# Packed parameters, a planar image, two batches in an order of their own, and late routing, in a fused image-and-text transformer layer

### What does this kernel compute?

```python
g = relu(x @ ccm + ccm_bias - shifts) ...           # colour matrix, curve of 16 points, 1x1 conv, clip
h = concatenate([tok(x), txt], axis=1)              # (8, 384, 256)
n = layernorm(h)
c_kv = n @ W_DKV                                    # 64 wide
k, v, q = c_kv @ W_UK, c_kv @ W_UV, n @ W_UQ        # 16 heads of 16
h = h + softmax(causal(q k^T / 4)) v @ W_O
n = layernorm(h)
scores = softmax(n @ router_w); top 2 of 8 experts per token
for k in 0, 1: each expert takes its first 384 tokens (in order), gelu(xe @ w1[e]) @ w2[e],
               scattered back, times the token's weight
h = h + sum over k + bias
```

### Which lines change?

On the host side the inputs are laid out anew: the six parameter tensors and the bias become one vector, the five matrices one tensor of 128 rows (W_DKV padded to 128 columns, W_UK and W_UV to 128 rows with zeros), and the image goes to (batch, partition, channel, row, column).

- SyncE loads the vector, the matrices in two parts, and then image 2, the first empty rows, batch 0's spills half by half, with each half's stacks loaded behind its six spills. ScalarE loads image 0, batch 0's text, image 1, the other text.
- The loop starts at -1. Ahead of it each engine has batch 0's preparation and batch 1's up to the transposed tokens, in an order of their own: VectorE copies batch 0's keys and one half of its tokens, ScalarE the queries and the other half. Batch 1's twelve query and key steps stand in turn -1, in four banks.
- `ckvT` has 128 partitions, the latents are 128 columns wide, and keys and values are projected from all 128 rows.
- The last routing: at n = 16 TensorE puts `contexts_back` ahead of batch 6's `router`; batch 6's and 7's logits and ranks lie in `s_bank`; batch 7's second `project` has a bank of its own and follows the first at n = 16; its two `rows_back` have a bank each. VectorE does batch 6's `weigh` and `place` at n = 17 behind batch 7's normalised rows and its bias add, which was GpSimd's.
- `send` goes by choice first, tile second; the second choices of batch 7 have a semaphore of their own. GpSimd no longer waits for the DMAs at the end of front; SyncE does in experts, ahead of the rows. The wait for the stores goes to GpSimd's first scatter.
- `turning(count)`: spare matmuls of 128 x 128 on the identity, whose result nobody reads, 60 and 40 at the start, 10, 20, 60, 40 and 220 in and after turn 16.

```diff
-        ckvT = buf("ckvT", [LAT, T])
+        ckvT = buf("ckvT", [P, T])
...
-        xin = [wr[q][:, 0:IT * W * CH].rearrange("p (j w c) -> p j w c", j=IT, c=CH) for q in range(2)]
+        xin = [wr[q][:, 0:CH * IT * W].rearrange("p (c j w) -> p c j w", j=IT, c=CH) for q in range(2)]
...
+        def project_bank(b, k):
+            return s_bank[:, 2, :] if b == B - 1 and k else M[0]
...
+        EARLY_ORDER = (((0, 0), (1, 0), (2, 0), (0, 1), (1, 1), (3, 0), (0, 2), (1, 2), (2, 1), (3, 1), (2, 2), (3, 2)),
+                       tuple((k, i) for i in range(3) for k in range(4)))
+        EARLY_BANKS = (("s0", "s1", "s2", "t0"), (1, "C", "t0", "t1"))
...
+            sp.dma_start(prm[:, :], rows_to_all(params, NPRM)).then_inc(prm_in, 16)
+            sp.dma_start(mat[:, 0:MAT_WO], mats[:, 0:MAT_WO]).then_inc(mats_in, 16)
+            sp.dma_start(mat[:, MAT_WO:NMAT], mats[:, MAT_WO:NMAT]).then_inc(rest_in, 16)
+            load_x(2)
+            for i in range(2):
+                empty_rows(i)
+            for half in range(2):
+                for i in range(3):
+                    spill(0, 2 * half, (i,))
+                    spill(0, 2 * half + 1, (i,))
+                load_stack(0, half)
...
-            for q in range(2):
-                pool.wait_ge(sent[q], 16 * (B // 2) * NT * TOPK)
...
+            def turning(count):
+
+                for _ in range(count):
+                    pe.matmul(t_bank[:, 1, 0:P], ident_b[:, :], ident_b[:, :], start=True, stop=True)
+
             pe.wait_ge(consts, 5)
             pe.wait_ge(masks, 6)
-            pe.wait_ge(mats_in, 16 * NMAT)
+            pe.wait_ge(relu_done, 1)
+            turning(60)
+            for c in range(KC):
+                tokens_back(0, c, c)
+            pe.wait_ge(mats_in, 16)
             pe.wait_ge(prepared, 1)
+            latents(0, "C")
+            for k, stage in EARLY_ORDER[0]:
+                query_key(0, k, stage)
+            for i in range(2):
+                token_values(0, i, i)
+            turning(40)
+            for c in range(KC):
+                tokens_back(1, c, c)
...
-                        if routed:
+                        if routed and n < OVER:
                             router(b - 2)
                         if prev:
-                            contexts_back(n - 1, 1, routed)
+                            contexts_back(n - 1, 1, routed and n < OVER)
+                        if routed and n >= OVER:
+                            router(b - 2)
...
+                        if p == 3 and n == OVER:
+                            project(b - 1, 1)
+                            ranks(b - 2)
+                            turning(60)
...
+                        if n == LAST - 2 and p == 1:
+                            turning(40)
+                        if n == LAST - 2 and p == 3:
+                            turning(220)
...
+            for i in range(6):
+                colours(0, i)
+            dve.wait_ge(mats_in, 16)
+            dve.tensor_scalar(uq, uq, float(SCALE), None, ALU.mult).then_inc(prepared, 1)
+            curve(0)
+            curve_rest(0)
+            norms(0)
+            variances(0)
+            colours(1, 0)
+            scaled(0)
+            tokens_back(0, 1, 1)
+            for i, (k, stage) in enumerate(kk for kk in EARLY_ORDER[0] if kk[0] % 2):
+                if i < 3:
+                    colours(1, i + 1)
+                keys(0, k, stage)
...
+                        if p == 1 and n == OVER + 1:
+                            keep_ranks(b - 2)
                         if p == 2 and live(b - 1):
                             scaled2(b - 1)
+                        if p == 2 and b - 1 == B - 1:
+                            last_residual(b - 1)
+                        if p == 2 and n == OVER + 1:
+                            weigh(b - 2)
+                            place(b - 2)
...
-            for u in range(2):
+            sp.wait_ge(sent[0], 16 * (B // 2) * NT * TOPK)
+            sp.wait_ge(sent[1], 16 * ((B // 2) * NT * TOPK - NT))
+            load_rows(0)
+            sp.wait_ge(sent_last, 16 * NT)
+            for u in range(1, NX):
                 load_rows(u)
             for i in range(2):
                 load_weights(1, i)
-            for u in range(2, NX):
-                load_rows(u)
```

More of the change, by code:

```diff
@@ L112, in front @@
     NG = 2
[L113 removed]
+    FIRST, LAST = -1, 2 * B + 4
     def live(b):
@@ L220, in front @@
         mats_in = sem("mats_in")
-        text_in = sem("text_in")
+        rest_in = sem("rest_in")
+        text_in = [sem(f"text_in{i}") for i in range(2)]
         x_in = [sem(f"x_in{q}") for q in range(2)]
@@ L280, in front @@
         res_done = sem("res_done")
-        res_out = sem("res_out")
-        sent = [sem(f"sent{q}") for q in range(2)]
+        res_last = sem("res_last")
         C = banks[1]
+        OVER = 2 * B
         M = [banks[0], t_bank[:, 2, :]]
@@ L479, in _ @@
                     if b == 1:
-                        pool.wait_ge(mats_in, 16 * NMAT)
-                    if live(b - 1):
+                        pool.wait_ge(prm_in, 16)
+                    if live(b - 1) and b < B:
                         residual(b - 1)
-            for q in range(2):
-                pool.wait_ge(sent[q], 16 * (B // 2) * NT * TOPK)
         @block.tensor
@@ L495, in scores @@
                     pe.wait_ge(stack_in[half], 16 * NL * (b + 1))
+                if m == 0 and grp == 0:
+                    for i in range(3):
+                        release(f"s{i}")
                 if m:
@@ L680, in _ @@
                     if p == 3:
-                        routed = not odd and live(b - 2)
+                        routed = not odd and live(b - 2) and n != OVER
                         if routed:
@@ L696, in _ @@
                         scores(n + 1, p, 1)
-                    if odd and p and live(b + 2) and b + 2:
+                    if odd and p and late(b + 2):
                         query_key(b + 2, p - 1, 2)
-                    if not odd and p == 0 and live(b + 1) and b + 1:
+                    if not odd and p == 0 and late(b + 1):
                         query_key(b + 1, 3, 2)
@@ L835, in gates @@
                 act.activation(expd[:, :, :], shifted[:, :, :], ACT.Exp).then_inc(gate_exp, 1)
+            for d in range(CH):
+                colours(0, d)
+            for c in range(CH):
+                relus(0, c)
+            for d in range(CH):
+                colours(1, d)
+            tokens_back(0, 0, 0)
+            latents(0, "C")
+            for k, stage in EARLY_ORDER[0]:
+                if k % 2 == 0:
+                    query_key(0, k, stage)
+            for i in range(2):
+                token_values(0, i, i)
+            for c in range(CH):
+                relus(1, c)
+            for c in range(KC):
+                tokens_back(1, c, c)
             for n in range(FIRST, LAST):
@@ L1116, in _ @@
                               ALU.mult).then_inc(shifts_made, 1)
-            dve.wait_ge(mats_in, 16 * NMAT)
-            dve.tensor_scalar(uq[:, :, :], uq[:, :, :], float(SCALE), None, ALU.mult).then_inc(prepared, 1)
+            for i in range(6):
[13 more added lines that the diff above has]
+                keys(0, k, stage)
+            for i in range(4, 6):
+                colours(1, i)
+            curve(1)
+            curve_rest(1)
+            norms(1)
+            variances(1)
+            scaled(1)
             for n in range(FIRST, LAST):
@@ L1169, in _ @@
                             scaled(b + 2)
-                        if n == FIRST + 1 and p == 3:
-                            for i in range(4):
-                                colours(1, i)
                         if p == 3 and live(b - 1):
-                            residual(b - 1, 0, 0)
+                            residual(b - 1, 0)
+                        if p == 3 and n == OVER:
+                            residual(b - 1, 1)
 def s_region(bank, j, i):
```

350 lines of the change are left out of this document (201 added, 149 removed).

### Where does the old version spend its time?

How to read it: one execution, slowest core, us unless ns; L and a number is a source line. 1 busy time by engine, 2 the same in 40 slices (tenths; PEclk the granted TensorE clock), 3 DMA queues, 4 the chain that set the end, 5 groups by cost and what they waited for, 6 DMA issues and landing times. The chain is left out here.

```text
span 764.3 us, 13676 instructions
## 1 busy us (share of the span) xinstructions
PE 647.1 (85%) x5136; PEld 519.2 (68%) x5136; DVE 418.7 (55%) x1003; ACT 388.5 (51%) x806; POOL 306.5 (40%) x393
## 2 busy tenths in 40 slices
PE   0447889999999989899998505999999999999993
PEld 0123555666666656666675305999999999999992
DVE  5524847687787887866674433544444444444320
ACT  2333658585665748556465005554455445445540
POOL 4100000010310404022044344978888888887233
PEclk9977989999989999999999556999999999999997
DMA  5157846656280634619211114344444444542113
GB/s 185 42 124 198 224 102 155 177 137 164 72 222 17 173 64 114 137 51 254 60 64 41 49 65 139 112 97 97 104 105 102 100 113 124 130 99 43 21 21 41
DMA packets 59410, 82.90 MB, mean 108 GB/s; under 512 B 6480, under 2 KB 50650, under 8 KB 59344
## 3 DMA queue, kind: packets, MB, share of 16 engines
q1 hardware_dynamic: 46912, 66.72, 31.4%
q0 software_dynamic: 9216, 12.41, 9.9%
q10 hardware_dynamic: 3216, 2.89, 1.2%
HBM read 50.30 MB, written 31.78 MB: 107 GB/s over the span
## 5 line engine op out<-in xcount | busy, mean ns | idle before, releaser
L1385 DVE TENSOR_TENSOR hl<-h,hh 128x384 fp32r<-128x384 f32 x128 | 103.6, 809 | 156.1 <-ACT h L1342 155.8
L920 DVE TENSOR_REDUCE mx<-s_bank 128x2 f32<-128x256 f32 (+2 forms) x192 | 124.0, 684 | 68.1 <-PE s_bank L504 67.8
L1339 ACT ACTIVATE hh<-t_bank 128x384 fp32r<-128x384 f32 x128 | 63.0, 492 | 133.4 <-PE t_bank L1427 131.1
L762 ACT ACTIVATE pt<-t_bank 128x512 f32<-128x512 f32 x128 | 76.3, 597 | 72.6 <-PE t_bank L525 72.0
L1308 POOL DMA_INDIRECT out<-yo,xr x48 | 74.8, 1558 | 72.2 <-ACT yo L1350 62.4
L1298 POOL TENSOR_TENSOR wl<-wr,wh 128x256 fp32r<-128x256 f32 x112 | 94.6, 877 | 1.2
L524 PE MATMUL t_bank<-qs,ks 98*128 98x384 bf16 (+2 forms) x384 | 87.1, 279 | 3.4 <-DMA qs<-mT 2.6
L1427 PE MATMUL t_bank<-xh,wh 128*128 128x384 f32 x256 | 87.0, 340 | 0.0
L1427 PE MATMUL t_bank<-xl,wh 128*128 128x384 f32 x256 | 86.5, 338 | 0.0
L1427 PE MATMUL t_bank<-xh,wl 128*128 128x384 f32 x256 | 86.4, 337 | 0.0
L503 PE MATMUL s_bank<-ks,qs 96*128 96x128 bf16 (+2 forms) x384 | 82.1, 282 | 4.7 <-DMA ks<-qk_scratch 4.1
(11 more groups left out here) (159 smaller groups left out, 1491.3 us busy)
## 6 DMA issues: line engine op xcount, KB each, us to landing
wr<-in_L_ffn_w SPq DMA_DIRECT2D x16, 1024.0 KB, 5.9
qk_scratch<-part SPq DMA_DIRECT2D x96, 96.0 KB
slot_rows<-empty SPq DMA_DIRECT2D x6, 1040.0 KB, 8.7
xr<-slot_rows SPq DMA_DIRECT2D x16, 390.0 KB, 3.3
wr<-in_x SPq DMA_DIRECT2D x7, 768.0 KB, 7.0
qs<-qk_scratch SPq DMA_DIRECT2D x16, 288.0 KB, 4.7
ks<-qk_scratch SPq DMA_DIRECT2D x16, 288.0 KB, 5.5
qs<-qk_scratch SPq DMA_DIRECT2D x16, 192.0 KB, 4.8
```

Source lines behind the costliest of these rows:

```text
L762: ins = act.activation(pt[:, p, unit // 2, 0:AT[1]], bank, ACT.Exp)
L920: ins = dve.tensor_reduce(mx[:, p // 2, j, 2 * (p % 2):2 * (p % 2) + 2], pair_region(s_bank, j), AX_X, ALU.max)
L1339: act.activation(hh[:, f, :], h_banks[f % NH], ACT.Gelu_apprx_tanh)
L1385: dve.tensor_tensor(hl[:, f, :], h[f % 2][:, :], hh[:, f, :].bitcast(F32), ALU.subtract).then_inc(hl_done, 1)
```

### How fast was the old version?

| | |
|---|---|
| median of 3 runs | 764.49 us (763.65 to 765.76) |
| the profiled execution | 766.04 us, span of its trace 764.3 us |
| TensorE busy | 647.1 us (85% of the span), mean granted clock 0.937 |
| VectorE, ScalarE, GpSimd busy | 418.7, 388.5, 306.5 us |

### Faster or slower?

Change in run time: -3.4%.

The changed kernel takes 737.66 us (median of 9 runs, 735.74 to 741.61), against 764.26 for the kernel before on the same chip: a ratio of 0.9655, 95% interval 0.9633 to 0.9677. The forecast was 734.0, with 718 to 749 as its range. The profiled execution took 739.88, with a span of 738.0.

What follows compares the result with a forecast made beforehand. The prediction saw TensorE nearly full in attention turns and experts, starved at the start and before the experts. Span 764.3 less 20.0 (start), 2.0 (turns), 8.7 (tail) gave 733.6, as median 733.8; range 718 to 749.

Steps and rivals of the forecast that it cites:

- (f): Turn in which only scores run: 16.5 us instead of 22.3, mostly ScalarE's copies, a gain of 5.8 (bounds 13 and 22).
- (d): Tokens to stack load: 6.2 us less by fewer projections at the upper level, 3.3 by fewer spills; load begins at 34.7.
- (a): Arrival of inputs at the start: fewer loads bring the first colour at 8.3 instead of 12.30, 4.0 us off.
- (b): Scaling of the query matrix moves behind VectorE's colour sums, which begin 1.7 us sooner after the colours, at 10.1.
- a possible delay by SyncE's 1.1 MB: Parameters and matrices loaded beside the image delay it towards 10.8 us; the sum would end 3.3 higher, at 737.
- (c): Colour sums to tokens: planar image makes six sums save 0.9 us; batch 0's tokens at 21.4, 6.2 earlier.
- The rival of the low clock: Clock stays low in spite of spare matmuls, at the start and in the tail: 757 us; chance 0.08.
- (e): Stack load itself stays 8.6 us, turn 0's scores from 43.3; batch 1's tokens at 41 to 43, just covered.
- Turn 0: Turn after the score-only one, DMA engines at 0.98: coming sooner after the same bytes, it gives 1.5 us back.
- Turns: Attention turns: 2.0 us gained from what full depth might save in clock (bounds 2 lost, 9 gained).
- Tail: Last contexts to experts: twelve row DMAs in a row, landing wait moved to SyncE; 8.7 us (3 lost, 12 gained).
- signs named ahead: Expected trace marks, among them first query projection in 1.5 us, first score at 43 to 44, hidden matmuls about 439.

Runs made afterwards that it cites:

- Experiment 8: Changed kernel with parameters and matrices loaded in parts again, six loads on SyncE's queue and seven on ScalarE's: 744.23 us, ratio 0.9737 to the kernel before.
- experiment 1: Changed kernel with all spare matmuls left out, at the start and in the tail: 740.19 us, ratio 0.9682 to the kernel before.
- experiment 7: Changed kernel with 110 and 130 spare matmuls at the start instead of 60 and 40: 734.25 us, ratio 0.9619 to the kernel before.
- experiment 10: Changed kernel with batch 2's colours ahead of the score-only turn and four pieces of empty rows two turns later: 731.50 us, ratio 0.9584 to the kernel before.
- experiment 12: Changed kernel with early batch 2 colours, 110 and 130 spare matmuls at the start, later empty rows, and spare matmuls ahead of the experts: 727.21 us, ratio 0.9529.
- experiment 6: Changed kernel with ScalarE making batch 2's three colours ahead of the score-only turn: 737.93 us, ratio 0.9657 to the kernel before.
- experiment 9: Changed kernel with the last four of six pieces of empty rows written two turns later: 740.14 us, ratio 0.9691 to the kernel before.
- experiment 4: Changed kernel with latents, keys and values computed on 64 rows or columns again instead of 128: 738.65 us, ratio 0.9661 to the kernel before.

### Why was the prediction right, and where it was not?

The side was right, and so was where the gain lay: the start and the tail gave it, the turns little. The step that missed most is (f); (d) missed too, and some of the rest agreed by luck.

- **(a), (b) arrival:** first colour at 8.71 for 8.3, sums at 9.55 for 10.1. The image landed no later than 7.41, 6.6 us behind its issue at 0.78, as the earlier trace rows had it for a first load. That the first colour agrees is luck: the landing was 0.9 earlier than forecast, and behind it stood a table load of 1.28 us that the sum left out; in the kernel before it ran from 9.00, while the parameters were still on their way. The Trainium skill, "DMA: Bandwidth & Descriptors", section "Issuing engines are not separate DMA queues", has it that loads started from different engines run on the same 16 DMA engines and interleave. The forecast had taken from that a possible delay by SyncE's 1.1 MB; none showed here, 6.6 us against 6.5. Experiment 8 puts the arrival as a whole at 6 to 7 us.
- **(c) tokens:** 21.20 for 21.4. Planar sums 754 ns for 751.
- **(d) stack load:** 35.93 for 34.7. The sixty spare matmuls brought the upper level (the granted clock rises at 16.6, and the transposes take 0.55 for 0.88 without them) but didn't hold it: they end 2.87 us ahead of the tokens, the clock falls at 23.4, and latents and the first query take 2.35 and 2.37 where the forecast had 1.5. The rival of the low clock was right so far. Another 1.2 went into the spill that was slow to issue (experiment 1). Without spare matmuls the load begins at the same time, with 110 at 33.26 (experiment 7).
- **(e) first score:** 44.96 for 43.3. It waits for the stacks, as forecast. The last of the six loads was issued at 39.09 and took 5.8 us to land, at 44.87 (below; KB, us from issue to landing); in each of the thirteen profiles the first score comes 0.09 behind that landing. So (e) carries on the 1.2 of (d) and adds 0.4 for a longer load, 9.0 for 8.6. Batch 1's tokens, at 41.84 within the forecast 41 to 43, were covered: their transposes were done by 43.44. But TensorE had waited for them 5.62 us, the granted clock had fallen at 40.5, and so it entered the next turn at the lower level.

```profile
ks<-qk_scratch SPq DMA_DIRECT2D x1, 96.0 KB, 5.8
```

- **(f) score-only turn:** 20.3 for 16.5, inside the bounds but the largest error. Both explanations are shown, at 3.0 and 3.5 us: without the wait for the colours it takes 17.3 (experiment 10, where the clock rose late, as here, and the empty rows were moved), without the lower level 16.8 (experiment 7), without either 14.3 (experiment 12). The sum had put both at nothing: TensorE's entry at the lower level, and that VectorE's maxima stand behind a sum that waits for ScalarE's row.
- **Turn 0:** I added 1.5 for crowding, 23.3. The profile has 20.5, but the kernels that leave it alone have 23.2 in the middle. The number stands, the one profile was lucky. By the medians of experiments 6, 9 and 10 the empty rows matter only once the colours are early.
- **Turns:** 1.4 for 2.0. The reason I gave for a possible gain, full depth, takes away the dip of the earlier trace rows and gains no time, as others come (experiment 4). Which other part gives the 1.4 was not tried.
- **Tail:** 7.9 for 8.7. First row DMA 15.57 behind the last contexts for 15.3, twelve in a row 1.28 apart, TensorE ready at 431.5 (32.5 behind, for 31.3), the experts' start at the lower level, as forecast. The drain took 5.0 for 4.2 in this execution and 4.2 in most others, which would make it 8.7.

The gain of span was forecast as 20.0 + 2.0 + 8.7 = 30.7 and was 17.3 + 1.4 + 7.9 - 0.3 = 26.3; of the 4.4 between, (f) is 3.8 and (d) with (e) 1.7, against 2.8 better in turn 0, which was luck; turns, tail and experts make up the rest. Of the signs named ahead, the first query projection (2.37 for 1.5), the first score (44.96 for 43 to 44), the first exponential (65.3 for near 60) and the hidden matmuls (442.8 for 439) were off.

### What carries over to other kernels?

Spare matmuls pay only where they reach up to the work that they are for: a row that ended 2.9 us early raised the level, lost it again in the gap and moved the first score by nothing; two rows longer by 50 and 90 matmuls left no such gap, brought the first exponential 6.3 us earlier in the profile and lowered the median by some 3. Ask of a wait that looks long whether it ended last: TensorE idled 5.62 us for tokens, but the stacks landed 1.4 behind the transposes of those tokens. When a stage is moved into a stretch that was idle, list for every engine what now stands ahead of the releasing instruction in its queue; here a colour behind a row of copies held two other engines. An edit without effect alone can be the other half of a gain: moving the empty rows did nothing until the colours were early, and then the two gave 5 to 6.

### What did the runs show of the hardware?

The granted clock and the durations can disagree early in a trace. Without spare matmuls the stretch from 20 to 25 us reads a clock of 1.00, while the latents that begin in it take 2.90 us, against 1.53 at the upper level in experiment 7; the record's first change of level stands at 27.5 (timeline and stretches of experiment 1):

```profile
23.51 2.90 PE L656 MATMUL bank<-xnT,mat 128*128 128x384 f32 x4 [0.74 <-DVE xnT L1208]
...
20.00:25.00 5.00, 3.01 (x9) 2.06 (x10) 2.32 (x5) 0.49 (x1) 1.22 (x10) 1.00 1.03 316
```

GpSimd's part of the barrier costs about 4 us behind its last DMA even when nothing waits for the landing: the drain's record begins at 424.6, ahead of the last issues at 428.68, and the barrier opens 5.0 us behind the end of the last of them (4.1 to 4.2 in ten of the other kernels, 5.8 with the wait for the landing ahead of it).

TensorE's level varies from one execution to the next where it is near idle. Seven of the kernels have the same instructions up to batch 0's latents, and in all seven the granted clock rises during the sixty spare matmuls. In four it fell at 20.8 to 21.2, ahead of or within the transposes, and the latents took 2.90; in three it fell at 23.1 to 23.4, and they took 2.35 to 2.79. The Trainium skill, "TensorE: Matmul & The Clock Gate", section "What's actually happening", says that the number of slow matmuls at a start differs from run to run of one kernel; these seven agree with that. Turn 0, 18.9 to 24.3 in kernels that leave it alone, goes in part with the clock: the kernel with 18.9 reads 1.00 from 80 to 84, the changed one 0.68.
